# Running key-value sums over a group's chunks accumulated by TensorE in PSUM

## The chip, the cores and the metric

One Trainium2 chip, all 8 cores, one program on each. The time of a run is the device time of the slowest core in microseconds (us). Engines by their names in the profile: PE is TensorE, DVE VectorE, ACT ScalarE, POOL GpSimd, SP SyncE, which issues the DMAs; PEld is PE's weight load.

## What is computed

One transformer block over two sequences of 2048 tokens of width 256: a modulated layer norm, chunked linear attention with 16 heads of width 16, a residual, then a second modulated norm and a gated feed-forward with ternary weights. What bears on the change is the attention, cut to:

```python
def step(carry, inp):
    S, Z = carry
    qi, ki, vi, gi = inp              # one chunk of 64 tokens
    S = S + jnp.einsum('bhtd,bhte->bhde', ki, vi)
    Z = Z + ki.sum(axis=2)
    num = jnp.einsum('bhtd,bhde->bhte', qi, S)
    den = jnp.einsum('bhtd,bhd->bht', qi, Z)[..., None] + 1e-06
    return ((S, Z), gi * num / den)
_, out = lax.scan(step, (S0, Z0), (qc, kc, vc, gc))
```

The queries of a chunk see the sum of key-value products over all chunks up to and including their own.

## The kernel before

Four cores share a sequence; each owns 512 tokens and recomputes from the 1536 others (masked where they come later) only what its prefix needs. Tokens go in 8 groups of 256: 6 prefix groups, then the 2 own groups, i = 0 and 1. A group has two tiles s of 128 tokens, a tile two chunks c of 64, so an own group has four chunks.

For prefix groups the kernel makes keys (`rot` and `neg` by VectorE's `rotate`, POOL's `add_rope`, ScalarE's `exp`, VectorE's `elu_one` into `k_pre`) and sums keys times normed inputs in PSUM (`sum_prefix`, L1241). `prefix_state` (L1284) turns this into the state before the core's first own token, and `mask_prefix` (L873) masks it into `pre_state`. For an own group there are also values `v_ext` (L543, 64 columns of values and 4 of ones per quad of heads), a gate (L549) and queries `q_t` (L554). `sum_kv(i)` (L1261) forms for each chunk, half h and u of the features one product of 64 tokens by 64 by 68 in PSUM, 16 per group; those of c=0 and c=1 go to two banks. `mask_state` (L868) masks a bank into `kv_m[:, c]`, leaving the heads' own blocks. Then POOL's `add_state` (L375) adds the four chunks one after another into `state[:, j+1] = state[:, j] + kv_m`, over both groups, so that `state` holds running sums. `numerator_states(i)` (L1303) multiplies queries with `state`, `numerator(i)` (L1315) adds queries times `pre_state` in the same PSUM, and `gate_num` and `divide` on VectorE finish.

Every engine runs a queue in an order that is written out by hand at the end of its block, with semaphores for what it needs from others. Around the change these orders are:
- PE: ... `turn_queries(0)`, `sum_prefix(3)`, `mean_magnitudes`, `project_unit(7, "k")`, `sum_kv(0)`, `sum_prefix(4)`, `sum_prefix(5)`, `project_unit(7, "q")`, `prefix_state`, `mod_columns` (L1127, products of one column), `numerator_states(0)`, `numerator(0)`, `project_values(1)`, `turn_output(0, 0)`, `turn_output(0, 1)`, `sum_kv(1)`, `project_gate(1)`, `project_output(0, .)`, `turn_queries(1)`, a filler product, `numerator_states(1)`, `numerator(1)`, ...
- POOL: ... `add_rope(6)`, `add_rope(7)`, `output_split`, four `add_state(0, .)`, `add_rope(8)`, `add_rope(9)`, four `add_state(1, .)`, `bias_residual(1)` (L393), `inverse_std` (L399), ...
- DVE: ... `elu_one(6)`, `mask_state(0, 0)`, `elu_one(7)`, `mask_state(0, 1)`, `ternary(0)`, `rotate(8)`, `ternary(1)`, `mask_prefix`, `rotate(9)`, ..., `gate_num(0, .)`, `divide(0, .)`, `elu_one(8)`, `ternary(2)`, `mask_state(1, .)`, `attention_low(0, .)`, ...
- ACT: ... `values(1)`, `attention_high(0, 0)`, `exp(9)`, `attention_high(0, 1)`, `gate_tanh(1)`, `load_silu` (L602), `queries(1)`, ...

Projections (L1196, L1198, L1200) are products of 128 rows by 128 columns; `sum_offsets` begins with one of 2 rows (L1137). A product of two float32 operands is two records in the trace, one of float16 is one.

Of the kernel before, what the change touches and what calls it, by code (L numbers as in the profile page):

```python
# [17 lines left out]
ALU = mybir.AluOpType  # L18
ACT = mybir.ActivationFunctionType

P = 128
# [4 lines left out]
CS = 64  # L26
# [64 lines left out]
def block_kernel(nc, x, small_t, c_rows_t, rope_t, w_mod_a, w_mod_b, w_k, w_vqg, b_attn, w_out, b_out, w_up, w_gate, w_down,  # L91
                 mask_t, out):
    ctx = ExitStack()
    with ctx:
        def sb(name, shape, dt=F32):
            return ctx.enter_context(nc.sbuf_tensor(name, shape, dt))
# [77 lines left out]
        kv_m = sb("kv_m", [P, 2, TILES * DC, QW])  # L174
        state = sb("state", [P, 1 + OG * CH, DC, QW])
# [153 lines left out]
        def _(pool):  # L329
# [13 lines left out]
            nc.gpsimd.memset(state[:, 0], 0.0).then_inc(const_made, 1)  # L343
# [22 lines left out]
            def add_state(i, n):  # L366

                s, c = n // 2, n % 2
                pool.wait_ge(kv_masked, 2 * i + min(n, 1) + 1)
                j = CH * i + n  # L370
                if j:
                    pool.wait_ge(state_made, j)
                else:
                    pool.wait_ge(const_made, 4)
                nc.gpsimd.tensor_tensor(state[:, j + 1], state[:, j], kv_m[:, c, DC * s:DC * (s + 1)], ALU.add).then_inc(state_made, 1)  # L375
# [53 lines left out]
            add_state(0, 0)  # L429
            add_state(0, 1)  # L430
            add_state(0, 2)
            add_state(0, 3)
            add_rope(8)
            add_rope(9)
            add_state(1, 0)
            add_state(1, 1)
            add_state(1, 2)
            add_state(1, 3)
# [15 lines left out]
        def _(act):  # L454
# [84 lines left out]
            def values(i):  # L539

                act.wait_ge(v_projected, i + 1)
                act.wait_ge(const_made, 5)
                nc.scalar.activation(v_ext[:, i, :, :, 0:QF], by_tile(VALUE).rearrange("p s (h v) -> p s h v", v=QF), ACT.Copy,  # L543
                                     scale=S_O / S_QKVG).then_inc(v_copied, 1)
# [142 lines left out]
        def _(dve):  # L687
# [119 lines left out]
            def value_weights():  # L807
# [4 lines left out]
                dve.wait_ge(const_made, 5)  # L812
# [273 lines left out]
        def _(pe):  # L1086
# [159 lines left out]
            def sum_kv(i):  # L1246
# [41 lines left out]
            def numerator_states(i):  # L1288

                pe.wait_ge(q_copied, i + 1)  # L1290
                pe.wait_ge(state_made, CH * (i + 1))
                if i == 0:
                    pe.wait_ge(kv_masked, 2)
                else:
                    pe.wait_ge(num_gated, 2 * i)
                    pe.wait_ge(x1_made, TILES * i)
                for s in range(TILES):
                    for h in range(DC):
                        for u in range(2):
                            f = slice(QF * u, QF * (u + 1))  # L1300
                            for c in range(2):
                                toks = slice((2 * s + c) * CS, (2 * s + c + 1) * CS)
                                nc.tensor.matmul(ps_num[u][CS * c:CS * (c + 1), DC * s + h], q_t[f, i, h, toks],  # L1303
                                                 state[f, 1 + CH * i + 2 * s + c, h], start=s == 0 and h == 0, stop=False, skip_group_check=True)

            def numerator(i):

                pe.wait_ge(pre_masked, 1)
                for s in range(TILES):
                    for h in range(DC):  # L1310
                        for u in range(2):
                            f = slice(QF * u, QF * (u + 1))
                            for c in range(2):
                                toks = slice((2 * s + c) * CS, (2 * s + c + 1) * CS)
                                last = nc.tensor.matmul(ps_num[u][CS * c:CS * (c + 1), DC * s + h], q_t[f, i, h, toks],  # L1315
                                                        pre_state[f, h], start=False, stop=True, skip_group_check=True)
# [210 lines left out]
```

## Time and profile before

| | before |
|---|---|
| median of 2 runs | 106.59 us (106.39 to 106.79) |
| the profiled execution, its own time | 107.67 us |
| its span on the slowest core, core 3 | 105.9 us |
| spans of the eight cores | 99.4 to 105.9 us |
| busy share PE, DVE, ACT, POOL | 88%, 75%, 57%, 45% |
| mean granted PE clock, core 3 (all cores) | 0.931 (0.931 to 0.983) |

The span runs from the first to the last instruction of a core. A granted clock of 1.0 is 2.4 GHz, 0.5 is 1.2 GHz. The busy time of PE counts overlapping matmuls once, with modelled ends, so starts are safer to read than durations.

### The profile page before, as it was taken

The page shows a single profiled execution, that of the slowest core. Times are in us where ns is not written, and L with a number is a line of the kernel's source. Part 1 is how long each engine was busy: PE and PEld are TensorE (multiplying, and loading weights), DVE is VectorE, ACT ScalarE, POOL GpSimd, SP SyncE. Part 2 cuts the span into 40 slices and gives each one's busy share as a digit, 9 for nine tenths or more (in the row PEclk, how much of TensorE's full clock was granted, in tenths as well). Part 3 has the DMA queues.
Part 4 walks back from the last instruction along what each step waited for, and adds up shares of the span by engine and source line. Part 5 has one row for each costly group of instructions (what it writes and reads, how often), then busy time and mean ns, then how long its engine had stood idle before and what let it go on. Part 6 is the DMA issues. An engine that isn't in the chain of part 4 may idle for free.

```text
span 105.9 us, 2261 instructions; the slowest of 8 cores (99.4 to 105.9 us)
## 1 busy us (share of the span) xinstructions
PE 92.7 (88%) x845; PEld 79.4 (75%) x845; DVE 79.2 (75%) x198; ACT 60.5 (57%) x112; POOL 47.4 (45%) x65
## 2 busy tenths in 40 slices
PE   5916935999999999999999999998878999999960
PEld 5905815788598996888878898687766988888850
DVE  0483419995999999998979963988799992992261
ACT  4314192468999997998890440378060485566000
POOL 6040320013456538768766854049200407099360
PEclk9997695569999999999999995799999999999998
DMA  2899999998999500000000000000000000000005
GB/s 53 190 174 240 219 222 280 364 330 226 260 316 294 181 16 6 0 0 0 0 0 6 0 0 9 0 0 0 9 0 0 0 6 0 0 0 0 6 1 197
DMA packets 5407, 9.55 MB, mean 90 GB/s; under 512 B 402, under 2 KB 2962, under 8 KB 5396
## 3 DMA queue, kind: packets, MB, share of 16 engines
q1 hardware_dynamic: 5396, 9.40, 31.4%
q8 instruction: 7, 0.11, 0.5%
q14 instruction: 4, 0.03, 0.2%
HBM read 8.87 MB, written 0.52 MB: 89 GB/s over the span
## 4 chain that ended last, share of the span: by engine, by line
PE 65%; DMA 11%; DVE 9%; ACT 6%; SPq 3%; issue 3%; POOL 1%
DMA x_sb<-in_x 11%; PE bank L1241 8%; PE bank L1373 7%; PE bank L1374 7%; PE bank L1196 5%; PE bank L1198 5%; PE bank L1200 5%; PE bank L1091 4%; PE bank L1393 3%; PE bank L1166 3%; PE bank L1391 3%; PE bank L1204 3%; PE bank L1127 2%; PE bank L1153 2%; PE bank L1303 2%
## 5 line engine op out<-in xcount | busy, mean ns | idle before, releaser
L363 POOL TENSOR_TENSOR rot<-rot,neg 128x512 f32<-128x512 f32 x10 | 14.7, 1471 | 9.4 <-DVE neg L723 9.4
L1091 PE MATMUL bank<-mean_mat 128*128 128x128 f32 x78 | 15.3, 368 | 1.2 <-POOL mean_mat L334 1.2
L1198 PE MATMUL bank<-wa_lo,n_hi 128*128 128x256 f16 x56 | 15.7, 280 | 0.0
L1091 PEld LDWEIGHTS bank<-mean_mat 128*128 128x128 f32 x78 | 14.6, 282 | 1.5 <-POOL mean_mat L334 1.2
L1196 PE MATMUL bank<-wa_hi,n_hi 128*128 128x256 f16 x56 | 15.7, 280 | 0.0
L1200 PE MATMUL bank<-wa_hi,n_lo 128*128 128x256 f16 x56 | 15.7, 280 | 0.0
L1373 PE MATMUL bank<-n_hi,w 128*128 128x256 f16 x64 | 14.1, 273 | 0.3 <-DVE n_lo L934 0.3
L1374 PE MATMUL bank<-n_lo,w 128*128 128x256 f16 x64 | 14.1, 273 | 0.0
L353 POOL TENSOR_TENSOR rstd<-var_s,minus_half 128x4 f32<-128x4 f32 (+1 forms) x5 | 5.2, 1047 | 19.3 <-DVE var_s L702 19.2
L404 POOL TENSOR_TENSOR hid_lo<-n 128x512 f16<-128x512 f32 x7 | 8.9, 1298 | 6.2 <-ACT n L597 6.2
L1166 PE MATMUL bank<-small,n 128*128 128x128 f32 x32 | 5.9, 308 | 6.2 <-ACT n L566 4.7
L1241 PE MATMUL bank<-k_pre,n 128*128 128x256 f32 x48 | 11.1, 381 | 0.1
L1241 PEld LDWEIGHTS bank<-k_pre,n 128*128 128x128 f32 x48 | 8.9, 190 | 1.8 <-issue 0.5
L693 DVE BATCH_NORM_STATS2 stats<-x_sb 128x6 f32<-128x256 f32 x16 | 5.9, 413 | 4.8 <-DMA x_sb<-in_x 4.8
L1166 PEld LDWEIGHTS bank<-small,n 128*128 128x128 f32 x32 | 3.9, 154 | 7.4 <-issue 3.3
L566 ACT ACTIVATE n<-x_sb,offset,rstd 128x256 f32<-128x256 f32 x16 | 8.4, 597 | 1.6 <-POOL offset L357 1.6
L592 ACT ACTIVATE n<-bank,silu_scale 128x512 f32<-128x512 f32 x8 | 5.5, 682 | 6.4 <-PE bank L1374 5.6
L525 ACT ACTIVATE n_hi<-bank,ca_scale 128x256 f16<-128x256 f32 x16 | 6.6, 475 | 3.9 <-DVE ca_scale L755 3.6
L859 DVE SCALAR_TENSOR_TENSOR w<-wf,thr,w 128x1024 f16<-128x1024 f32 x6 | 8.6, 1438 | 0.0
L375 POOL TENSOR_TENSOR state<-state,kv_m 128x136 f32<-128x136 f32 x8 | 5.4, 669 | 7.3 <-DVE kv_m L868 6.5
L941 DVE SCALAR_TENSOR_TENSOR n<-n,bank 128x512 f32<-128x512 f32 x8 | 5.5, 685 | 3.6 <-PE bank L1374 2.1
L721 DVE TENSOR_TENSOR rot<-bank,rope 128x512 f32<-128x512 f32 x10 | 6.9, 686 | 1.3 <-PE bank L1204 1.2
(150 smaller groups left out, 220.1 us busy)
## 6 DMA issues: line engine op xcount, KB each, us to landing
x_sb<-in_x SPq DMA_DIRECT2D x8, 256.0 KB, 10.3
wf<-in_w_up SPq DMA_DIRECT2D x1, 1024.0 KB, 12.1
wf<-in_w_gate SPq DMA_DIRECT2D x1, 1024.0 KB, 14.2
wmod_b<-in_w_mod_b SPq DMA_DIRECT2D x1, 1024.0 KB, 16.1
wf<-in_w_down SPq DMA_DIRECT2D x1, 1024.0 KB, 17.5
wa<-in_w_vqg SPq DMA_DIRECT2D x1, 768.0 KB, 10.8
wmod_a<-in_w_mod_a SPq DMA_DIRECT2D x2, 256.0 KB, 9.6
wa<-in_w_k SPq DMA_DIRECT2D x1, 256.0 KB, 8.0
```

Source lines behind the costliest of these rows:

```text
L363: nc.gpsimd.tensor_tensor(pairs(rot[:, u % 2]), pairs(rot[:, u % 2]), pairs(neg[:, u % 2])[:, :, ::-1], ALU.add)\
L404: nc.gpsimd.tensor_tensor(hid_lo[:, i, 2 * p:2 * p + 2], hid[:, p], hid_hi[:, i, 2 * p:2 * p + 2], ALU.subtract)\
L566: nc.scalar.activation(n1[:, t], x_sb[:, t], ACT.Identity, scale=rstd[:, m:m + 1], bias=offset[:, m:m + 1])\
L859: nc.vector.scalar_tensor_tensor(w3_cut[n], wf_cut[n], thr[:, n // 2:n // 2 + 1], w3_cut[n], ALU.is_gt, ALU.mult).then_inc(ternary_made, 1)
L1091: nc.tensor.matmul(bank[b][:, 0:P], mean_mat[:], mean_mat[:], start=True, stop=True)
L1166: last = nc.tensor.transpose(dst[:, c], src[:, c * P:(c + 1) * P], ident)
L1196: nc.tensor.matmul(dst[:, s], n1_hi[:, g, c, toks], wa_hi[:, c, cols], start=s == 0 and c == 0, stop=False, skip_group_check=True)
L1198: nc.tensor.matmul(dst[:, s], n1_hi[:, g, c, toks], wa_lo[:, c, cols], start=False, stop=False, skip_group_check=True)
L1200: nc.tensor.matmul(dst[:, s], n1_lo[:, g, c, toks], wa_hi[:, c, cols], start=False, stop=False, skip_group_check=True)
L1241: last = nc.tensor.matmul(ps_m[:, c], n1[:, TILES * g + s, c * P:(c + 1) * P], k_pre[:, n % 2, s], start=n == 0 and s == 0 and c == 0, sto ...
L1373: nc.tensor.matmul(dst[:, e], w[:, c, ee], h2_hi[:, i, c], start=c == 0, stop=False)
L1374: last = nc.tensor.matmul(dst[:, e], w[:, c, ee], h2_lo[:, i, c], start=False, stop=c == DC - 1)
```

## The change

PE makes the running sums inside a group itself. For tile s and chunk c the product over the chunk's own 64 rows is replaced by products accumulated in PSUM: one of all 128 rows for each earlier tile t, then one of the rows 0 to 64(c+1) of tile s. `kv_m` now holds running sums, one buffer per group, and `numerator_states` reads it directly. `state` and its eight adds and the memset of its first entry are gone. For group 1, one POOL add makes `later_state`, the sum of `pre_state` and group 0's last running sum, and `numerator(1)` uses it in place of `pre_state`.

```diff
-            def add_state(i, n):
-                s, c = n // 2, n % 2
-                pool.wait_ge(kv_masked, 2 * i + min(n, 1) + 1)
-                j = CH * i + n
-                ...
-                nc.gpsimd.tensor_tensor(state[:, j + 1], state[:, j], kv_m[:, c, DC * s:DC * (s + 1)], ALU.add).then_inc(state_made, 1)
+            def add_state():
+                pool.wait_ge(kv_masked, 2)
+                pool.wait_ge(pre_masked, 1)
+                nc.gpsimd.tensor_tensor(later_state[:], pre_state[:], kv_m[:, 0, 1, DC:2 * DC], ALU.add).then_inc(state_made, 1)
 ...
             output_split()
-            add_state(0, 0)
-            ... (four calls)
             add_rope(8)
             add_rope(9)
-            add_state(1, 0)
-            ... (four calls)
+            add_state()
             bias_residual(1)
 ...
             def mask_state(i, c):
-                if i:
-                    dve.wait_ge(state_made, CH * i)
-                nc.vector.tensor_tensor(kv_m[:, c], ps_kv[i][c], mask[:], ALU.mult).then_inc(kv_masked, 1)
+                nc.vector.tensor_tensor(kv_m[:, i, c], ps_kv[i][c], mask[:], ALU.mult).then_inc(kv_masked, 1)
 ...
             def sum_kv(i):
                 for s in range(TILES):
                     for h in range(DC):
                         for u in range(2):
+                            f = slice(h * P + u * QF, h * P + (u + 1) * QF)
                             for c in range(2):
-                                r = slice(CS * c, CS * (c + 1))
-                                f = slice(h * P + u * QF, h * P + (u + 1) * QF)
-                                last = nc.tensor.matmul(ps_kv[i][c][QF * u:QF * (u + 1), DC * s + h], k_own[r, i, s, f],
-                                                        v_ext[r, i, s, 2 * h + u], start=True, stop=True)
+                                dst = ps_kv[i][c][QF * u:QF * (u + 1), DC * s + h]
+                                for t in range(s):
+                                    nc.tensor.matmul(dst, k_own[:, i, t, f], v_ext[:, i, t, 2 * h + u], start=t == 0, stop=False)
+                                r = slice(0, CS * (c + 1))
+                                last = nc.tensor.matmul(dst, k_own[r, i, s, f], v_ext[r, i, s, 2 * h + u], start=s == 0, stop=True)
 ...
             def numerator_states(i):
-                pe.wait_ge(state_made, CH * (i + 1))
-                if i == 0:
-                    pe.wait_ge(kv_masked, 2)
-                else:
+                pe.wait_ge(kv_masked, 2 * (i + 1))
+                if i:
 ...
-                                                 state[f, 1 + CH * i + 2 * s + c, h], ...
+                                                 kv_m[f, i, c, DC * s + h], ...
 ...
             def numerator(i):
-                pe.wait_ge(pre_masked, 1)
+                base = later_state if i else pre_state
+                pe.wait_ge(state_made if i else pre_masked, 1)
 ...
-                                                        pre_state[f, h], ...
+                                                        base[f, h], ...
```

With the memset gone, the waits for `const_made` 5 become waits for 4.

## Rows read from the trace of the kernel before

**Rows 1.** The page: busy time per engine, the chain's shares by engine.

```profile
PE 92.7 (88%) x845; PEld 79.4 (75%) x845; DVE 79.2 (75%) x198; ACT 60.5 (57%) x112; POOL 47.4 (45%) x65
...
PE 65%; DMA 11%; DVE 9%; ACT 6%; SPq 3%; issue 3%; POOL 1%
```

**Rows 2.** Timeline, core 3, PE and PEld: start, us, engine, line, tile, idle.

```profile
55.03 0.70 PE L1261 MATMUL bank<-v_ext,k_own 64*64 64x68 f32 x32
...
63.58 0.97 PE L1303 MATMUL bank<-state,q_t 64*64 64x68 f32 x32
...
68.68 0.70 PE L1261 MATMUL bank<-v_ext,k_own 64*64 64x68 f32 x32 [0.25 <-ACT v_ext L543]
...
55.85 3.32 PEld L1241 LDWEIGHTS bank<-k_pre,n 128*128 128x128 f32 x16 [0.25 <-DVE k_pre L743]
...
69.31 0.10 PEld L1196 LDWEIGHTS bank<-wa_hi,n_hi 128*128 128x128 f16 x1
...
73.70 0.56 PEld L1303 LDWEIGHTS bank<-state,q_t 64*64 64x64 f32 x32 [0.68 <-ACT q_t L554]
...
74.17 0.57 PEld L1315 LDWEIGHTS bank<-pre_state,q_t 64*64 64x64 f32 x32
```

**Rows 3.** Timeline, core 3, POOL.

```profile
56.32 3.63 POOL L375 TENSOR_TENSOR state<-state,kv_m 128x136 f32<-128x136 f32 x4 [1.15 <-DVE kv_m L868]
...
59.91 2.25 POOL L363 TENSOR_TENSOR rot<-rot,neg 128x512 f32<-128x512 f32 x1
...
63.38 1.27 POOL L363 TENSOR_TENSOR rot<-rot,neg 128x512 f32<-128x512 f32 x1 [1.22 <-DVE neg L723]
...
69.97 2.58 POOL L375 TENSOR_TENSOR state<-state,kv_m 128x136 f32<-128x136 f32 x4 [5.32 <-DVE kv_m L868]
...
72.51 1.26 POOL L393 TENSOR_TENSOR x_sb<-x_sb,bo_gated 128x512 f32<-128x512 f32 x1
```

**Rows 4.** Timeline, core 3, VectorE and ScalarE.

```profile
67.20 0.68 DVE L743 SCALAR_TENSOR_TENSOR k_own<-rot,neg 128x512 f32<-128x512 f32 x1
...
74.95 0.17 DVE L881 TENSOR_SCALAR den<-bank 128x16 f32<-128x16 f32 x1 [0.73 <-PE bank L1315]
...
68.03 0.60 ACT L543 ACTIVATE v_ext<-bank 128x512 f32<-128x512 f32 x1 [4.55 <-PE bank L1204]
...
71.06 0.60 ACT L549 ACTIVATE gate_t<-bank 128x512 f32<-128x512 f32 x1 [0.70 <-PE bank L1204]
...
73.07 0.58 ACT L554 ACTIVATE q_t<-bank 128x512 f32<-128x512 f32 x1
```

**Rows 5.** Timeline, core 3, PEld around prefix_state and mod_columns.

```profile
61.02 0.60 PEld L1284 LDWEIGHTS bank<-wv_sum,m_sum 128*64 128x64 f32 x16 [0.21 <-issue]
...
61.70 1.86 PEld L1127 LDWEIGHTS bank<-silu_c,wmod_b 128*128 128x128 f32 x16
```

**Rows 6.** Timeline, core 0, PE: the product of 2 rows and its followers.

```profile
19.40 0.28 PE L1137 MATMUL bank<-b_split,pick_b 2*128 2x256 f16 x1
...
19.61 0.28 PE L1141 MATMUL bank<-wa_hi,sa_rows_hi 128*128 128x256 f16 x1
...
19.73 0.27 PE L1142 MATMUL bank<-wa_lo,sa_rows_hi 128*128 128x256 f16 x1
```

**Rows 7.** Windows and timeline, core 3; timeline, core 1; page's clock slices, core 0.

```profile
63.40:67.30 3.90, 3.90 (x77) 3.20 (x77) 2.03 (x11) 0.09 (x1) 1.26 (x1) 0.56 0.03 6
...
65.38 0.40 PE L1196 MATMUL bank<-wa_hi,n_hi 128*128 128x256 f16 x1
...
67.28 0.28 PE L1196 MATMUL bank<-wa_hi,n_hi 128*128 128x256 f16 x1
...
62.90 0.70 PE L1303 MATMUL bank<-state,q_t 64*64 64x68 f32 x32
...
64.01 0.28 PE L1196 MATMUL bank<-wa_hi,n_hi 128*128 128x256 f16 x1
...
PEclk9998558999999999999999985999999999999998
```

More of the change, by code:

```diff
@@ L173, in block_kernel @@
         q_t = sb("q_t", [P, OG, DC, GT])
-        kv_m = sb("kv_m", [P, 2, TILES * DC, QW])
-        state = sb("state", [P, 1 + OG * CH, DC, QW])
+        kv_m = sb("kv_m", [P, OG, 2, TILES * DC, QW])
+        later_state = sb("later_state", [P, DC, QW])
         pre_state = sb("pre_state", [P, DC, QW])
@@ L342, in _ @@
             pool.wait_ge(picks_made, 4)
-            nc.gpsimd.memset(state[:, 0], 0.0).then_inc(const_made, 1)
             nc.gpsimd.memset(v_ext[:, :, :, :, QF:QW], 1.0).then_inc(const_made, 1)
@@ L364, in add_rope @@
                   .then_inc(rope_added, 1)
-            def add_state(i, n):
-                s, c = n // 2, n % 2
-                pool.wait_ge(kv_masked, 2 * i + min(n, 1) + 1)
-                j = CH * i + n
-                if j:
-                    pool.wait_ge(state_made, j)
-                else:
-                    pool.wait_ge(const_made, 4)
-                nc.gpsimd.tensor_tensor(state[:, j + 1], state[:, j], kv_m[:, c, DC * s:DC * (s + 1)], ALU.add).then_inc(state_made, 1)
+            def add_state():
+                pool.wait_ge(kv_masked, 2)
+                pool.wait_ge(pre_masked, 1)
+                nc.gpsimd.tensor_tensor(later_state[:], pre_state[:], kv_m[:, 0, 1, DC:2 * DC], ALU.add).then_inc(state_made, 1)
             def output_weights():
@@ L541, in values @@
                 act.wait_ge(v_projected, i + 1)
-                act.wait_ge(const_made, 5)
+                act.wait_ge(const_made, 4)
                 nc.scalar.activation(v_ext[:, i, :, :, 0:QF], by_tile(VALUE).rearrange("p s (h v) -> p s h v", v=QF), ACT.Copy,
@@ L811, in value_weights @@
                 dve.wait_ge(wv_bias_made, 1)
-                dve.wait_ge(const_made, 5)
+                dve.wait_ge(const_made, 4)
                 dve.wait_ge(s_wvqg, 16)
@@ L1290, in numerator_states @@
                 pe.wait_ge(q_copied, i + 1)
-                pe.wait_ge(state_made, CH * (i + 1))
-                if i == 0:
-                    pe.wait_ge(kv_masked, 2)
-                else:
+                pe.wait_ge(kv_masked, 2 * (i + 1))
+                if i:
                     pe.wait_ge(num_gated, 2 * i)
@@ L1303, in numerator_states @@
                                 nc.tensor.matmul(ps_num[u][CS * c:CS * (c + 1), DC * s + h], q_t[f, i, h, toks],
-                                                 state[f, 1 + CH * i + 2 * s + c, h], start=s == 0 and h == 0, stop=False, skip_group_check=True)
+                                                 kv_m[f, i, c, DC * s + h], start=s == 0 and h == 0, stop=False, skip_group_check=True)
             def numerator(i):
-                pe.wait_ge(pre_masked, 1)
+                base = later_state if i else pre_state
+                pe.wait_ge(state_made if i else pre_masked, 1)
                 for s in range(TILES):
@@ L1315, in numerator @@
                                 last = nc.tensor.matmul(ps_num[u][CS * c:CS * (c + 1), DC * s + h], q_t[f, i, h, toks],
-                                                        pre_state[f, h], start=False, stop=True, skip_group_check=True)
+                                                        base[f, h], start=False, stop=True, skip_group_check=True)
                 last.then_inc(num_made, 1)
```

6 lines of the change are left out of this document (removed).

## Prediction, written before the changed kernel was timed

> **What bounds the kernel now.** I read five views: the page, the granted clocks, the chain of waits, the timeline engine by engine between 54 and 76 us, and the matmul and weight-load rows for the tile shapes. The page gives TensorE (PE) 88% of the span and the chain gives it 65%; GpSimd (POOL) is busy 45% and holds 1% of the chain [rows 1]. A change that moves work from POOL to PE therefore moves it from an engine with air to the one that sets the end, unless the POOL work stood in a wait of PE. It did not, in either group:
>
> Group 0: `sum_kv(0)` starts at 55.03 and the prefix sum behind it at 55.85, released by VectorE's `k_pre` [rows 2]. From there PE's timeline has no gap up to `numerator_states(0)` at 63.58, nor behind it [rows 2, 7]. POOL's four adds ran from 56.32 to 59.95, so they were over 3.6 us before PE asked for them [rows 3].
>
> Group 1: the work is a single file. ScalarE's `v_ext` at 68.03 releases `sum_kv(1)` at 68.68; the gate projection starts at 69.31 and releases `gate_t` at 71.06; then a table load and `q_t` at 73.07; `numerator_states(1)` starts at 73.70, and the profile puts its wait on `q_t` [rows 2, 4]. POOL's four adds ended at 72.55, about 1.1 us before [rows 3]. So the eight adds are hidden, while every 0.1 us on `sum_kv` is 0.1 us on the path.
>
> **What the change removes.** Eight adds of 0.67 us and one memset leave POOL. Rope add 8 could start when its multiplies are done, 0.3 us earlier than 59.91 at most, but what it leads to on VectorE is the `k_own` at 67.20, behind the first group's division, and that ends at 67.88 against the 68.63 of `v_ext` [rows 3, 4]: nothing on the path. The residual bias (72.51) moves to about 65 and the inverse deviations behind it could start 0.7 us earlier; what they feed is queued behind `gate_num(1)`, which starts at 74.95 [rows 3, 4]. Value: 0. The two masks of group 1 no longer wait for `state_made`, which was complete at 59.95, before `sum_kv(1)` begins [rows 2, 3]: 0. No DMA moves.
>
> **What it adds off the path.** One POOL add (0.67) behind rope add 9, which ends at 64.65; its inputs are the masks behind `sum_kv(0)` and `prefix_state`, whose products end near 55.7 and 61.7, and are there by then [rows 2, 3, 5]. It is done near 65.3, is needed by `numerator(1)` at 74.2 [rows 2], and has the bias and the inverse deviations queued behind it with that same air: 0. The numerators keep their records, 32 and 32 per group, in the same shapes.
>
> **What it adds on the path.** `sum_kv` has per group 16 products now, each of two records, so 32, all in 64x64 tiles. After: in tile s=0, 4 of 64 rows and 4 of 128; in s=1, 8 of 128 rows (t=0) and then 4 of 64 and 4 of 128. That is 24 products, 48 records: 16 more. Two prices decide.
>
> The record: `numerator_states(1)` loads from 73.70 and `numerator(1)` from 74.17, same shape: 32 records over four tiles, 8 per tile, in 0.47, so 0.059 per record in its own tile [rows 2]. `prefix_state` is the nearest row for 128x64: 16 records, 8 per column tile, in 0.68 from its first load to the next shape's (61.02 to 61.70) [rows 5], so a record there costs about the same, and only two run side by side instead of four. So I keep 0.059.
>
> The Trainium skill, page TensorE: Matmul & The Clock Gate, section Packing small matmuls, says that a weight load overlaps a running matmul only when the row groups differ, and its section on LDWEIGHTS puts 64 columns at 53 ns; as an estimate that would add 40 x 0.053 = 2.1 us a group, 4.2 in all. `prefix_state`, all of whose records use all rows, does not bear it out: its 0.68 leaves no room for exposed loads.
>
> The change of tile shape: `sum_kv(1)` takes 0.63 from its first load to the next shape's, 68.68 to 69.31 [rows 2, 5]. Less 0.47 that is 0.16 for one change. `prefix_state` gives 0.68-0.47 = 0.21. At a matmul of 2 rows beside those of 128, with equal columns, the next one starts 0.21 later where the step is else 0.12: 0.09 for a change in rows alone [rows 6]. So the changes of shape that this trace shows cost 0.09 to 0.21, and height alone is enough. The new `sum_kv` alternates 64x64 and 128x64: 8 runs in s=0 (the last joined by the first of s=1, in the other column tile), then 64, 128, four times. 16 runs with 16 changes counting the exit. On the longest tile of each run stand 2 records in 12 runs and 4 in 4: 40 records.
>
> Length: 40 x 0.059 = 2.36, plus 16 x 0.14 = 2.24, is 4.60. I take 0.14, near the 0.16 of the same type and columns, and a little under since that row also staggers four tiles. With 0.09 it is 3.80, with 0.21 it is 5.72. Less today's 0.63 a group grows by 3.97 (3.2 to 5.1). Two groups: 7.94; less the hidden 0.19 in group 0, where PE would be free at 55.66 and waits for `k_pre` until 55.85: **+7.75** (+6.2 to +10.0). Everything after shifts alike: `kv_m`, `o_lo` and the gate projection keep their distances, since all start from the end of `sum_kv`.
>
> The Trainium skill, page TensorEngine Tiling (Array Packing), section Tiling Modes, says that a change of tiling mode, and not merely of tile, drains TensorE. By it each of the alternations pays; without it the sum is the second rival's. For the 2-row product the trace agrees, with 0.21 against 0.12.
>
> **The clock.** On core 3 PE fell from 2.4 to 1.2 GHz (granted mean 0.56 in 63.4 to 67.3), after small tiles and one-column products from 61.03 on [rows 7, 5]. Price: the two numerators took 63.58 to 65.38, 1.80, against 62.90 to 64.01, 1.11, on core 1 at full clock [rows 7]; and the nine matmuls from 65.38 to 67.28 took 1.90 where 9 steps of 0.12 are 1.08 [rows 6, 7]. Together 1.5. Core 0 fell at the same work too, in its slices with 8 and 5 [rows 7]. Two stretches of 4.6 us of small products with empty changes are more of that kind. The kernel's time is the slowest of eight cores, so I expect one fall more on the core that ends last, anywhere from none to two: **+1.5** (0 to +3.0).
>
> **Sum.** The profiled execution took 107.67 with its span of 105.9, 1.08 above the median of the two runs, 106.59; one fall of 1.5 is in it, and I add to the median: 106.59 + 7.75 + 1.5 = **115.8 us**, about 9% slower.
>
> **Rivals.**
> - The forecast itself, shape changes dear and one fall more on the last core: 115.8, chance 0.40.
> - *The same without a new fall of the clock*: 114.3, chance 0.28; nothing in the rows orders the two but that core 1 did the old small work without a fall and core 3 did not.
> - *Alternating heights changes nothing; only the side-by-side tiles are lost.* 24 records in each column tile, all through the upper rows: 24 x 0.059 + 0.16 = 1.58 a group, +0.95 twice, less 0.19: +1.7, 108.3, within 2%. For it: no row has 64x64 directly next to 128x64. Against it: the 2-row rows. Chance 0.12.
> - *A change of height costs only the exposed load*, 0.16-0.09 = 0.07: 16 x 0.07 + 2.36 = 3.48, +2.85 twice less 0.19: +5.5, 112.1. For it: part of 0.16 must be the first load, which nothing covers. Against it: with 0.09 shown for height alone, both parts should be paid. Chance 0.12.
> - *Not slower: the array packs the 48 records as tightly as the 32*, 0.02 each on average, 0.95 a group, +0.3 twice less 0.19, with up to 0.3 back if POOL's lighter load lets VectorE run freer (two equal rope adds took 2.25 and 1.27 [rows 3], so the two engines' work does bear on each other). 106.7. It decides if the product of 128 rows cost no second row tile; then both ends meet at no change. The eight adds would have to be what `numerator_states` waits for to give more, and [rows 2, 3] speak against it. Chance 0.08.
>
> **How the numbers follow.** Faster by over 2% (about what a measurement of this kernel tells from no change): 0.03, out of the last rival. Within 2%: 0.05 of it, and 0.12 of the second, 0.17. Slower: 0.40, 0.28 and 0.12, 0.80. The range leaves out the two cheap cases (0.2), starts under the third at 110.5, and reaches 119.0: 106.59 + 10.0 + 1.5 = 118.1, or both falls on the central sum, 117.3, with a little over.
>
> **What would show it.** Right: `sum_kv` with 48 records lasting 4 to 5 us in both groups, gaps between runs; prefix sums shifted by 3.8; `numerator_states(0)` 3.8 and `numerator_states(1)` 7.75 later with `q_t` still its releaser; POOL down by some 4.7 us with nothing moved; PE's share of the chain up. Wrong: `sum_kv` under 2 us (second rival); `numerator(1)` waiting for POOL's add; or the clock rows equal to those before, which takes the 1.5 away.

## The result and the profile after

| | before | after |
|---|---|---|
| median of all executions | 106.9 us (106.22 to 107.86, 10) | 117.43 us (114.08 to 118.29, 11) |
| ratio, with its 95% interval | | 1.0705 (1.0625 to 1.0784) |
| the profiled execution, its own time | 107.67 us | 114.08 us |
| its span on the slowest core | 105.9 us, core 3 | 112.3 us, core 2 |
| busy share PE, DVE, ACT, POOL | 88%, 75%, 57%, 45% | 89%, 70%, 54%, 38% |

Slower. The ratio puts the change at +7.5 us on 106.9 (+6.7 to +8.4), which is 114.4 us. It is made of undisturbed executions; the median of all eleven is 3 us higher, because in most of them the core that ended last had a granted clock near 0.92, and the experiment `e7_change_again` shows in one of those what is behind such a number.

The page of after, its busy time, its clock slices and the chain, against [rows 1]:

```profile
PE 99.4 (89%) x877; PEld 84.2 (75%) x877; DVE 79.1 (70%) x198; ACT 60.7 (54%) x112; POOL 42.3 (38%) x57
...
PEclk9996785599999999999999999999999999999998
...
PE 70%; DVE 10%; DMA 10%; SPq 3%; issue 2%; ACT 2%
```

POOL gave up 5.1 us and eight instructions net; PE took 6.7 us and 32 records, and its share of the chain went from 65% to 70%. POOL's 1% of the chain is gone, and the time rose by more than that.

The timeline of after, core 2, PEld and PE from the first `sum_kv` (now L1247 for the product of an earlier tile and L1249 for the tile's own) to the second group's numerators (L1288), against [rows 2, 5]:

```profile
54.66 1.96 PEld L1249 LDWEIGHTS bank<-v_ext,k_own 64*64 64x64 f32 x15 [0.21 <-issue]
...
56.76 0.19 PEld L1249 LDWEIGHTS bank<-v_ext,k_own 64*64 64x64 f32 x2
...
57.02 0.20 PEld L1247 LDWEIGHTS bank<-v_ext,k_own 128*64 128x64 f32 x4
57.13 0.46 PEld L1249 LDWEIGHTS bank<-v_ext,k_own 128*64 128x64 f32 x4
57.66 0.20 PEld L1247 LDWEIGHTS bank<-v_ext,k_own 128*64 128x64 f32 x4
...
59.32 3.32 PEld L1226 LDWEIGHTS bank<-k_pre,n 128*128 128x128 f32 x16
...
64.50 0.60 PEld L1271 LDWEIGHTS bank<-wv_sum,m_sum 128*64 128x64 f32 x16 [0.21 <-issue]
...
67.05 0.70 PE L1288 MATMUL bank<-kv_m,q_t 64*64 64x68 f32 x32
...
70.46 0.66 PE L1151 MATMUL bank<-small,o 128*128 128x128 f32 x4 [0.59 <-DVE o L877]
71.11 2.07 PE L1249 MATMUL bank<-v_ext,k_own 64*64 64x68 f32 x15
...
75.73 0.10 PEld L1181 LDWEIGHTS bank<-wa_hi,n_hi 128*128 128x128 f16 x1
...
80.12 0.70 PE L1288 MATMUL bank<-kv_m,q_t 64*64 64x68 f32 x32 [0.49 <-ACT q_t L541]
```

`sum_kv(0)` lasts from 54.66 to 59.32, 4.66 us, and `sum_kv(1)` from its first load at 71.07 to 75.73, again 4.66. In the second tile the pattern repeats every 0.64 us (57.02, 57.66): four products, three of all rows and one of 64, which makes two changes of height. (A row of the timeline names the shape of its first record, so the one at 57.13 holds two records of 64 rows as well.) Inside a run the loads in one tile start 0.055 to 0.06 us apart; across a change the next load starts 0.204 to 0.208 later. The two records at 56.76 and the next run at 57.02 have one such step of each kind between them. The numerators of group 1 still wait for `q_t`, as in [rows 2].

To see where the time went I took the distance between the first records of the same pieces of PE's program, core by core, so that a core's earlier start or end doesn't enter. At full clock they agree within 0.03 us on all cores, but for the last one on core 0 of before, which is 0.3 longer:

| from, to | before | after | difference |
|---|---|---|---|
| `sum_kv(0)`, `prefix_state` | 6.00 | 9.83 | +3.83 |
| `prefix_state`, `numerator_states(0)` | 2.55 | 2.55 | 0 |
| `numerator_states(0)`, `sum_kv(1)` | 3.70 | 4.02 | **+0.32** |
| `sum_kv(1)`, `numerator_states(1)` | 5.05 | 9.04 | +3.98 |
| from there to the first up projection | 7.14 | 7.14 | 0 |
| from there to the end | 25.02 | 25.02 | 0 |

The sum is +8.13. The profiled spans differ by 6.4: core 3 of before had a fall of the clock at its numerators that makes the third distance 5.10 (63.58 to 68.68 in [rows 2]), core 2 of after had none, which gives 8.13 less 5.10 plus 3.70, and its `sum_kv(0)` began 0.37 earlier (54.66 against 55.03): 8.13 - 1.40 - 0.37 = 6.36.

Two of the three terms are `sum_kv`, as forecast. The third, 0.32, was not forecast. It lies between the numerators and the first turn of the output, and VectorE and POOL show it. First the timeline of before, core 1, at full clock (its `numerator_states(0)` starts at 62.90, [rows 7]):

```profile
65.24 0.69 DVE L892 TENSOR_TENSOR o<-gated,rden 128x256 f32<-128x256 f32 x2
...
65.98 0.66 PE L1166 MATMUL bank<-small,o 128*128 128x128 f32 x4 [0.27 <-DVE o L892]
66.63 0.70 PE L1261 MATMUL bank<-v_ext,k_own 64*64 64x68 f32 x32
```

and the timeline of after, core 2, of the same place:

```profile
69.39 1.01 DVE L877 TENSOR_TENSOR o<-gated,rden 128x256 f32<-128x256 f32 x2
...
68.09 0.47 POOL L369 TENSOR_TENSOR later_state<-pre_state,kv_m 128x136 f32<-128x136 f32 x1
68.52 1.27 POOL L387 TENSOR_TENSOR x_sb<-x_sb,bo_gated 128x512 f32<-128x512 f32 x1
```

The division starts 2.34 us behind `numerator_states(0)` in both (65.24 less 62.90, 69.39 less 67.05). But its pair of instructions takes 1.01 instead of 0.69, and the turn that waits for the first starts at 3.41 instead of 3.08. The residual bias on POOL, which has moved up, is in flight from 68.52 to 69.79 and so lies over the first 0.40 us of the division.

### The profile page after: what moved, and what is told of

Read it like the earlier page. It is cut to its first block, busy times and chain, and to the rows that moved or that the text cites. A ratio compares the mean times of both kernels' runs of the same rounds, so it can differ in the third digit from the quotient of the medians.

```text
span 112.3 us, 2308 instructions; the slowest of 8 cores (108.4 to 112.3 us)
## 1 busy us (share of the span) xinstructions
PE 99.4 (89%) x877; PEld 84.2 (75%) x877; DVE 79.1 (70%) x198; ACT 60.7 (54%) x112; POOL 42.3 (38%) x57
## 4 chain that ended last, share of the span: by engine, by line
PE 70%; DVE 10%; DMA 10%; SPq 3%; issue 2%; ACT 2%
DMA x_sb<-in_x 10%; PE bank L1226 8%; PE bank L1359 6%; PE bank L1249 6%; PE bank L1360 6%; PE bank L1181 5%; PE bank L1183 5%; PE bank L1185 5%; PE bank L1076 4%; PE bank L1151 4%; PE bank L1379 3%; PE bank L1377 3%; PE bank L1189 3%; PE bank L1247 2%; PE bank L1112 2%
## 5 line engine op out<-in xcount | busy, mean ns | idle before, releaser
L393 POOL TENSOR_TENSOR rstd<-var,minus_half 128x1 f32<-128x1 f32 x4 | 2.3, 581 | 18.2 <-DVE var L898 18.2
L1249 PE MATMUL bank<-v_ext,k_own 64*64 64x68 f32 (+1 forms) x64 | 8.6, 239 | 0.0
```

The lines of the kernel that those rows point to most:

```text
L1249: last = nc.tensor.matmul(dst, k_own[r, i, s, f], v_ext[r, i, s, 2 * h + u], start=s == 0, stop=True)
```

## The experiments

Two theories stood for the +8: the changes of tile height (64 against 128 rows) inside `sum_kv`, or the products of full height themselves, which can only run two side by side, and of which there are 8 more a group. Their times and ratios, with the sum of the differences of the distances above at full clock:

| | median, us | ratio (95%) | distances, us | ratio less 1, in us |
|---|---|---|---|---|
| e1_grouped | 108.5 | 1.0143 (1.0022 to 1.0265) | +2.4 | +1.5 |
| e2_full_rows | 108.83 | 1.0173 (1.0009 to 1.0336) | +2.8 | +1.9 |
| e3_alternate_only | 115.29 | 1.0789 (1.0610 to 1.0968) | +6.9 | +8.5 |
| e4_no_running_sums | 106.74 | 1.007 (1.002 to 1.012) | +0.3 | +0.7 |
| e5_folded_prefix | 105.8 | 0.9967 (0.992 to 1.0013) | -0.4 | -0.4 |
| e6_half_grouped | 111.91 | 1.0543 (1.0450 to 1.0635) | +5.8 | +5.8 |
| e8_bias_held | 106.19 | 1.0025 (0.9973 to 1.0077) | 0 | +0.3 |
| e9_bias_early | 105.9 | 0.9954 (0.9897 to 1.0011) | 0 | -0.5 |
| e11_grouped_bias_held | 107.98 | 1.0192 (1.0091 to 1.0294) | +2.1 | +2.1 |

The kernel before had a median of 107.21 beside e1 to e4, 106.74 beside e5 to e7, 106.65 beside e8 and e9, and 107.31 beside e10 and e11. The last column is the ratio less one times that. e10 was run once, without a ratio, and e7 is the change itself. The distances repeat to some hundredths of a us; the ratios, with half widths of 0.5 to 2 us, can't show terms of 0.3, so those are read from the distances.

### The same products, sorted by height

```diff
-                            for c in range(2):
-                                ...
-                                for t in range(s):
-                                    nc.tensor.matmul(dst, k_own[:, i, t, f], v_ext[:, i, t, 2 * h + u], start=t == 0, stop=False)
-                                r = slice(0, CS * (c + 1))
-                                last = nc.tensor.matmul(dst, k_own[r, i, s, f], v_ext[r, i, s, 2 * h + u], start=s == 0, stop=True)
+                            product(0, s, s, h, u, slice(0, CS), s == 0 and h == 0, s == 0)
+                for h in range(DC):
+                    for u in range(2):
+                        product(0, 1, 0, h, u, slice(0, P), False, True)
+                for s in range(TILES):
+                    for h in range(DC):
+                        for u in range(2):
+                            for t in range(s + 1):
+                                last = product(1, s, t, h, u, slice(0, P), t == 0, t == s)
```

`product(c, s, t, h, u, rows, start, stop)` is the one matmul of chunk c of tile s with the keys and values of tile t.

> The changed kernel with the same 24 products per group in sum_kv, in another order: all eight of 64 rows first, then all sixteen of 128 rows, so that the tile shape changes twice per group in place of sixteen times. Theory 1 (a change of shape costs 0.14 to 0.2 us, a record 0.059 in its column tile): 24 x 0.059 + 2 x 0.17 = 1.75 us for sum_kv, 1.1 us over the kernel before in each group, less 0.19: about 109.0 us, some 5 us under the changed kernel. Theory 2 (products of full height are dear in themselves, whatever their order): nothing moves, 114.4 us, sum_kv stays at 4.6 us.

Measured: 108.5 us, 1.0143 (1.0022 to 1.0265). The timeline of core 2, PEld:

```profile
54.53 1.70 PEld L1243 LDWEIGHTS bank<-v_ext,k_own 64*64 64x64 f32 x48 [0.21 <-issue]
56.30 3.32 PEld L1226 LDWEIGHTS bank<-k_pre,n 128*128 128x128 f32 x16
...
68.05 1.73 PEld L1243 LDWEIGHTS bank<-v_ext,k_own 64*64 64x64 f32 x48 [0.20 <-issue]
69.85 0.10 PEld L1181 LDWEIGHTS bank<-wa_hi,n_hi 128*128 128x128 f16 x1
```

The same 48 records and the same arithmetic take 1.77 and 1.80 us instead of 4.66: the order alone was worth 2.9 us a group. (The row names the shape of its first record; 32 of the 48 have 128 rows.)

### The alternation alone, in the kernel before

```diff
-                                r = slice(CS * c, CS * (c + 1))
+                                r = slice(0, CS * (c + 1))
```

> The kernel before with one edit: the product of a tile's second chunk in sum_kv takes the rows 0 to 128 in place of 64 to 128 (so POOL's sums count a first chunk twice). Still 32 records per group, POOL's eight adds in place, but 64 and 128 rows alternate: 16 runs of 2 records. Theory 1: 16 x (2 x 0.059 + 0.14) = 4.1 us for sum_kv, 3.5 us more per group, less 0.19: 113.7 us. Theory 2 (a price per record, 4.6 us for 48): at most 3.1 us for 32, 111.6 us; and if only the full height counts, less.

Here the chunk c=1 takes all 128 rows of its tile, so its bank holds both chunks' products and the running sums count the first twice: same 32 records, but the height changes with every product. Measured: 115.29 us, 1.0789 (1.0610 to 1.0968). The timeline of core 1, PEld:

```profile
49.19 4.10 PEld L1261 LDWEIGHTS bank<-v_ext,k_own 64*64 64x64 f32 x32 [0.21 <-issue]
53.37 5.01 PEld L1241 LDWEIGHTS bank<-k_pre,n 128*128 128x128 f32 x16
...
60.23 0.60 PEld L1284 LDWEIGHTS bank<-wv_sum,m_sum 128*64 128x64 f32 x16 [0.21 <-issue]
```

4.18 us against 0.63 for the same number of records. So the price is of the change of height and not of more work. Nor is it of the change of bank from product to product, which before has as well. As an estimate, 16 runs of 2 records, 32 x 0.059 = 1.89 of 4.18, leave 2.29 for 16 changes, **0.143 us each**. The change itself gives 4.66 less 40 x 0.059 = 2.36, so 2.30 for 16: 0.144. The single loads show the same without the division: in `sum_kv(1)` on core 0 of this run the 16 steps from a product's first record to its second are 0.055 us each, and the 15 steps from one height to the other 0.204 to 0.208, some 0.15 more.

The Trainium skill, page TensorEngine Tiling (Array Packing), section Tiling Modes, says that TensorE is drained when the tiling mode is changed, and not when only the tile is; e1 and the change agree with it, with 2 changes at 1.77 us and 16 changes at 4.66 for the same records, and so does e3, with 4.18 in place of 0.63.

The second row of the fence shows more: the prefix sum behind it takes 5.01 us to load instead of 3.32. The windows of the same core (start and end, length, busy time of PE, PEld, DVE, ACT, POOL with their instructions, granted clock, DMA share, GB/s):

```profile
49.20:53.50 4.30, 4.30 (x34) 3.16 (x34) 0.78 (x3) 0.57 (x2) 0.14 (x1) 1.00 0.02 4
53.50:56.90 3.40, 3.40 (x9) 2.68 (x10) 3.40 (x6) 0.00 (x0) 2.61 (x3) 0.50 0.00 0
```

Behind 4.2 us of alternating small products at 2.4 GHz the clock fell to 1.2 GHz for 3.4 us, and the distance to `prefix_state` is 11.04 instead of the 9.35 of cores without the fall: +1.7. In this execution five cores (1 to 5) fell at the end of `sum_kv(0)` or behind it, and five (1, 4, 5, 6, 7) at `sum_kv(1)`, where one fall costs 1.45 (10.0 against 8.57). The one on core 6, which began 3.1 us into `sum_kv(1)` and lasted 6.8 us, costs 2.8. The expected 113.7 had no such fall, and 115.3 is 1.6 above it; that the falls make this difference fits in size, but no run separates it.

### All rows everywhere

```diff
-                                r = slice(0, CS * (c + 1))
+                                r = slice(0, P)
```

> The changed kernel with every product of sum_kv taken over all 128 rows; the running sum of the first chunk of a tile then holds its second chunk too, which leaves out the order of the two. Same 48 records in the same order, no change of height left. Theory 1: 24 x 0.059 + 0.21 = 1.63 us for sum_kv, 108.7 us in all. Theory 2 (full height is what costs): sum_kv at 4.6 us or more, 114.4 us or more.

In the changed kernel: 24 products of all rows and no other height; the first chunk of each tile then contains the second as well. Measured: 108.83 us, 1.0173 (1.0009 to 1.0336). The timeline of core 2, PEld, around `sum_kv(0)`:

```profile
53.95 0.60 PEld L1249 LDWEIGHTS bank<-v_ext,k_own 128*64 128x64 f32 x16 [0.21 <-issue]
...
55.92 3.32 PEld L1226 LDWEIGHTS bank<-k_pre,n 128*128 128x128 f32 x16
```

1.97 us, far from 4.66, so full height as such is not the cost. It is 0.34 more than the 1.63 that I had worked out from 24 records in a column tile at 0.059 and one exit. The first 16 records take 0.60 for their loads, as `prefix_state` does, so the excess is in the second tile, where eight records in a row go to the same column tile. The single loads there show up to five steps of 0.059 in a row, with none in the other column tile between them, where elsewhere two loads start within one such step. An order that alternates the column tiles was not tried.

The Trainium skill, page TensorE: Matmul & The Clock Gate, section Packing small matmuls, says that a weight load is pulled ahead of running matmuls where the row groups don't conflict, or into the background weight buffer. All records here have the same rows, and 16 of them in two column tiles took 0.60 us of loads at a stretch, where 16 steps of 0.059 one after another would be 0.94. So the two column tiles worked side by side though the row groups were the same, and of the two grounds that the page names the first is not what allowed it; whether the second did is not shown.

### Half of it sorted

```diff
+                for c in range(2):
+                    for h in range(DC):
+                        for u in range(2):
+                            product(c, 0, 0, h, u)
+                for h in range(DC):
+                    for u in range(2):
+                        for c in range(2):
+                            for t in range(2):
+                                last = product(c, 1, t, h, u)
```

> The changed kernel with the products of the first tile of a group sorted by height, those of the second tile left as they are: the same 48 records, 10 runs of one shape in place of 16. Theory 1: the longest column tile of the runs has 4, then 6 records, then 2 and 4 in turn four times: 34 x 0.059 + 10 x 0.14 = 3.4 us for sum_kv, 1.2 us per group under the changed kernel, so 112.0 us. If only the count of records or the height mattered: 4.65 us and 114.4 us.

Ten runs in place of 16, the records unchanged. Measured: 111.91 us, 1.0543 (1.0450 to 1.0635). The timeline of core 1, PEld:

```profile
54.76 3.37 PEld L1244 LDWEIGHTS bank<-v_ext,k_own 64*64 64x64 f32 x48 [0.21 <-issue]
58.20 3.32 PEld L1226 LDWEIGHTS bank<-k_pre,n 128*128 128x128 f32 x16
```

3.44 us. With 2, 10 and 16 changes the same 48 records take 1.77, 3.44 and 4.66: the cost per change is 0.21 between the first two and 0.20 between the last two. That is a straight line, and it is steeper than 0.144, since a change also ends the side-by-side work of the run before it: the records on the longest tile, added up run by run, are 24, 34 and 40. With them 34 x 0.059 + 10 x 0.143 gives the 3.44. So 0.144 is the price of a change where the records are counted run by run, and 0.2 is what one change fewer saves in this kernel.

### The change without its running sums

```diff
-                                for t in range(s):
-                                    nc.tensor.matmul(dst, k_own[:, i, t, f], ...)
-                                r = slice(0, CS * (c + 1))
+                                r = slice(CS * c, CS * (c + 1))
```

> The changed kernel with the 16 products of 64 rows per group of the kernel before in sum_kv; the running sums inside a group are left out. This is the part of the change that takes the eight adds away from POOL, alone. Theory 1 (the adds were hidden): 106.9 us, the same as before within 0.3 us, sum_kv 0.63 us. Rival (the adds or the waits for them stood on the path): 0.5 to 1 us under the kernel before.

Everything else of the change stays, POOL's queue above all; each chunk's own sum stands in place of the running sum. Measured: 106.74 us, 1.007 (1.002 to 1.012). The timeline of core 1:

```profile
62.84 0.70 PE L1286 MATMUL bank<-kv_m,q_t 64*64 64x68 f32 x32
...
66.90 0.70 PE L1247 MATMUL bank<-v_ext,k_own 64*64 64x68 f32 x32
...
65.18 1.01 DVE L877 TENSOR_TENSOR o<-gated,rden 128x256 f32<-128x256 f32 x2
...
64.31 1.27 POOL L387 TENSOR_TENSOR x_sb<-x_sb,bo_gated 128x512 f32<-128x512 f32 x1
```

Removing the eight adds brings no gain: `sum_kv` is back at 0.66 us, and the time is not below that of before. The 0.3 of the other term is still there: from 62.84 to 66.90 are 4.06 us between matmuls (3.73 in before, 62.90 to 66.63), with the division at 1.01. So that term belongs to POOL's side of the change and not to `sum_kv`. Two things on that side can do it: the bias add that lies over the division, or the reads of the new buffers.

### The bias held back

```diff
             add_state()
+            pool.wait_ge(kv_masked, 3)
             bias_residual(1)
```

> The kernel of e4_no_running_sums (the changed kernel with the old 16 products per group, the running sums left out) with one more line: POOL waits for the first mask of group 1 before it runs bias_residual(1). In e4 that add moved ahead and ran beside VectorE's division of group 0, whose two instructions took 1.01 us where the kernel before has 0.69, and sum_kv(1) began 4.02 us after numerator_states(0) in place of 3.70 on cores at full clock. Theory 3 (the moved POOL add slows the division, which stands on the path through turn_output): division back to 0.69, that distance back to 3.70, 0.3 us less in all. Rival (the distance comes from something else in the change, such as the source of the numerators): it stays at 4.02.

The kernel of e4 with the bias add behind group 1's first mask. Measured: 106.19 us, 1.0025 (0.9973 to 1.0077). The timeline of core 0:

```profile
63.81 0.70 PE L1287 MATMUL bank<-kv_m,q_t 64*64 64x68 f32 x32
...
67.54 0.70 PE L1248 MATMUL bank<-v_ext,k_own 64*64 64x68 f32 x32
...
66.15 0.69 DVE L878 TENSOR_TENSOR o<-gated,rden 128x256 f32<-128x256 f32 x2
...
69.06 1.27 POOL L387 TENSOR_TENSOR x_sb<-x_sb,bo_gated 128x512 f32<-128x512 f32 x1 [3.75 <-DVE kv_m L854]
```

With the add gone from beside it the division is 0.69 again and the distance 3.73. The new buffers are cleared; what is left is the place of the add.

### The bias early, in the kernel before

```diff
             add_rope(9)
+            bias_residual(1)
             add_state(1, 0)
```

> The kernel before with one step moved: bias_residual(1) runs on POOL directly after rope add 9, ahead of group 1's four adds. Nothing else. Theory 3: the division of group 0 takes 1.01 us in place of 0.69, sum_kv(1) begins 4.02 us after numerator_states(0) at full clock, and the kernel is 0.3 us slower. Rival: 3.70, no change.

Measured: 105.9 us, 0.9954 (0.9897 to 1.0011). I had expected 4.02 for the distance, and that missed. The timeline of core 2:

```profile
58.38 0.70 PE L1303 MATMUL bank<-state,q_t 64*64 64x68 f32 x32
...
62.11 0.70 PE L1261 MATMUL bank<-v_ext,k_own 64*64 64x68 f32 x32
...
60.71 0.69 DVE L892 TENSOR_TENSOR o<-gated,rden 128x256 f32<-128x256 f32 x2
...
59.41 1.27 POOL L393 TENSOR_TENSOR x_sb<-x_sb,bo_gated 128x512 f32<-128x512 f32 x1
```

The bias add runs from 59.41 to 60.68 and the division starts at 60.71. In the changed kernel the 0.47 us add of `later_state` stands ahead of the bias and pushes it into the division; without it the bias is just done. The miss sharpens the claim: it is not the order in the queue that costs, it is the overlap in time.

### An add in front of the early bias

```diff
             add_rope(9)
+            add_base()
+            bias_residual(1)
```

> The kernel of e5_folded_prefix with bias_residual(1) moved up behind POOL's add of the prefix, so that rope add 9, one add of 0.47 us and the residual bias follow each other as in the changed kernel. In e9 the bias add, with no add ahead of it, ended 0.03 us before the division began and cost nothing. Theory 3: here it ends 0.4 us into the division, whose first instruction takes 0.67 us in place of 0.36, and sum_kv(1) begins 4.02 us after numerator_states(0) on cores at full clock. Rival (something else in the changed kernel lengthens the division): 0.36 and 3.70.

This is the kernel of e5 (below) with the bias moved. One execution: 106.1 us. The timeline of core 0:

```profile
58.41 0.70 PE L1315 MATMUL bank<-state,q_t 64*64 64x68 f32 x32
...
62.47 0.70 PE L1273 MATMUL bank<-v_ext,k_own 64*64 64x68 f32 x32
...
60.75 1.01 DVE L904 TENSOR_TENSOR o<-gated,rden 128x256 f32<-128x256 f32 x2
...
59.45 0.47 POOL L386 TENSOR_TENSOR later_state<-pre_state,state 128x136 f32<-128x136 f32 x1
59.88 1.27 POOL L404 TENSOR_TENSOR x_sb<-x_sb,bo_gated 128x512 f32<-128x512 f32 x1
```

Now the bias is in flight until 61.15, the division starts at 60.75, and the loss is back: 1.01 and 4.06. The first of the two divisions alone takes 0.68 us instead of 0.36; it ends at 61.43, which is 0.28 behind the end of the bias, where most of its own 0.36 still had to be done. A second profile of the change (the section on it is below) has a shorter overlap. There, on core 0, the clock fell at the numerators and the division came later; the timeline:

```profile
67.96 0.78 DVE L877 TENSOR_TENSOR o<-gated,rden 128x256 f32<-128x256 f32 x2
...
66.86 1.26 POOL L387 TENSOR_TENSOR x_sb<-x_sb,bo_gated 128x512 f32<-128x512 f32 x1
```

The bias ends at 68.12, the first division takes 0.44 us and ends at 68.40, again 0.28 behind it. With overlaps of 0.40 and 0.16 us the end keeps the same distance from the end of the bias, so VectorE's instruction waited for it, more than it slowed down. On cores 3, 5 and 7 PE fell at the numerators, the division came after the bias, and it took 0.36: where the old delay exists, the new one is hidden under it.

The Trainium skill, page GPSIMD Engine Reference, section Specifications, says that GpSimd shares its SBUF interfaces with VectorE and contends with VectorE instructions that have two SBUF inputs. The division, `gated` times `rden`, is one, and e8, e9 and e10 agree: 0.36 without the neighbour, 0.68 with it.

### The sum of the prefix folded in, on POOL

```diff
+            def add_base():
+                nc.gpsimd.tensor_tensor(later_state[:], pre_state[:], state[:, CH], ALU.add)
...
             add_rope(9)
+            add_base()
...
             numerator_states(1)
-            numerator(1)
```

> The kernel before, with the one idea of the change that puts work on POOL: POOL adds pre_state to group 0's last state before it runs group 1's four adds, so numerator(1) and its 32 records go, and everything else stays. Theory 1 (POOL has air, PE sets the end, chain of group 1 in single file): the 32 records and their 0.5 us leave the path, nothing waits: 0.4 to 0.6 us under the kernel before, about 106.6 us. Rival (POOL's fifth add makes numerator_states(1) wait for its last state): the add is done near 65.4, four us before group 1's products, so this needs a delay that the trace does not show; then no gain.

One part of the change's idea, taken alone: group 1's adds start from `later_state`, so that `state` holds the prefix already and `numerator(1)` is not needed. Measured: 105.8 us, 0.9967 (0.992 to 1.0013), the distance from `numerator_states(1)` to the first up projection 6.70 in place of 7.14. The fold gives 0.44 us on the path, about the 0.47 of 32 records [rows 2]; the interval of the ratio reaches 1, so the times don't show a gain over the kernel before.

### The best form of the change

The sorted order of e1 and the held bias of e8 together.

> The change in its cheapest form: products sorted by height as in e1_grouped, and the residual bias held until group 1's first mask. Theory 1 and 3 together: 0.3 us under e1_grouped in every core at full clock, about 108.2 us, so still 1.5 us over the kernel before, since 16 more records and two tiles in place of four remain on PE. Rival (the two costs hide each other): as e1_grouped, 108.5 us.

Measured: 107.98 us, 1.0192 (1.0091 to 1.0294). The third distance is 3.70 again, where e1 has 4.02; `sum_kv` is as in e1. With 14 of the 16 changes of height and the overlap of the bias taken out, the change is still 2.1 us slower (1.0 to 3.2): the 16 more records a group, two side by side instead of four, and the two changes left are work on the path that the POOL adds never were.

### The change once more

No edit; this is a second profile of the changed kernel, for the clock.

> The changed kernel once more, on the chip that ran the other arrangements, for its sum_kv and for the clock behind it. Theory 1: sum_kv 4.65 us in both groups on every core, 114.4 us where no fall to 1.2 GHz comes behind sum_kv on the core that ends last, 1.5 us more for each that does; some cores show such a fall in the 4 us behind sum_kv(0) or sum_kv(1), as the kernel before does not. Rival (the stretch of alternating shapes does not bear on the clock): falls only around the numerators of group 0, as in the kernel before.

Median 116.63 us (113.81 to 118.05), the profiled execution 116.79. Windows of its core 2, columns as above:

```profile
70.80:72.90 2.10, 2.10 (x19) 1.52 (x19) 1.13 (x1) 1.67 (x4) 0.00 (x0) 1.00 0.00 0
72.90:79.70 6.80, 6.80 (x47) 5.01 (x44) 2.05 (x5) 0.00 (x0) 0.00 (x0) 0.50 0.00 0
79.70:82.90 3.20, 2.71 (x31) 2.37 (x32) 1.97 (x6) 2.57 (x4) 0.56 (x1) 1.00 0.00 0
```

Its timeline, PE, on core 1, where the clock didn't fall there:

```profile
65.66 2.07 PE L1249 MATMUL bank<-v_ext,k_own 64*64 64x68 f32 x15
...
74.67 0.70 PE L1288 MATMUL bank<-kv_m,q_t 64*64 64x68 f32 x32 [0.49 <-ACT q_t L541]
```

and on core 2:

```profile
70.83 2.07 PE L1249 MATMUL bank<-v_ext,k_own 64*64 64x68 f32 x15
...
82.77 0.70 PE L1288 MATMUL bank<-kv_m,q_t 64*64 64x68 f32 x32 [0.49 <-ACT q_t L541]
```

From `sum_kv(1)` to the numerators are 9.01 us on core 1 and 11.94 on core 2: the clock fell to 1.2 GHz 2.1 us into `sum_kv(1)` and stayed there for 6.8 us. Cores 4 and 7 show the same within 0.1. One such fall costs 2.9 us. I had expected 1.5, and `sum_kv` at 4.65 on every core; on these three it took 6.2 to 6.5. Core 0 fell at the numerators and not in `sum_kv`, and four cores fell at neither. The times of the change spread over 4.5 us, 113.8 to 118.3, which is 2.9 more than the 1.6 of before; that this fall is the cause in each is an inference, since only two of its executions have a profile.

## Why the prediction was right and where it failed

I forecast 115.8 us as the likeliest, a range of 110.5 to 119.0, and slower at 0.80. Both 114.4 (the ratio) and 117.43 (the median) lie in the range. The sum was right in its largest term, and in part by luck in the rest: a cost of 0.32 was missing from it, and the 1.5 for the clock is in neither profile at that size.

- **The adds are hidden.** Held: e4 and e8 have neither the eight adds nor the new products, and are not faster (1.002 to 1.012 and 0.9973 to 1.0077); in e8 every distance is that of before. POOL lost 5.1 us where I wrote some 4.7; its one new add took 0.47 and not 0.67.
- **The place on the path.** Held: both prolongations of `sum_kv` arrive in full at the end, `q_t` remains the releaser, and the distances behind are equal to 0.01 us.
- **The record at 0.059 and the change of shape at 0.14.** Held: 4.66 for a forecast of 4.60, on both groups; e3 and the change give 0.143 and 0.144, and the steps between single loads 0.055 to 0.06 in a run and some 0.15 more across a change. The rivals "height alternation is free" (1.58 a group) and "only the exposed load" (3.48) are out by e3, and "packs as tightly" (0.95) by e1 and e2, whose `sum_kv` take 1.77 and 1.97. The growth was +3.83 in group 0 (forecast 3.97 - 0.19 = 3.78) and +3.98 in group 1 (3.97).
- **"The residual bias (72.51) moves to about 65 ... Value: 0."** This step failed. I asked who waits for the bias and found nobody. I did not ask what would be running beside it in its new place. There it meets VectorE's first division, on the path, and costs 0.32 us (e4, e8, e10). The rows that I read could not show it: on core 3, with the clock fallen at its numerators, the division started at 66.60, and the bias, moved there behind rope add 9 (end 64.65) and an add of 0.47, would have ended near 66.4, as an estimate. On core 1, at full clock, rope add 9 ended at 63.97 and the division started at 65.24, so there the bias would have run until some 65.7, into the division. The sign was on my own list: in the last rival I noted that two equal rope adds took 2.25 and 1.27 [rows 3], and took it only as a chance of a gain.
- **"One fall more on the core that ends last ... +1.5."** The term failed as a single number. In the profiled execution of the change it is not there, and the last core has even lost one: core 3 of before fell at its numerators, core 2 of after did not. The ratio is met by the first rival, the same sum without a new fall (114.3 against 114.4). That it is met to 0.1 is luck: with the distances, +8.13 on its base of 106.59, the rival would have stood at 114.7. In the profiled execution of e7 it is there on three cores, but as 2.9 and not 1.5: the fall begins inside the alternating products and lasts 6.8 us, where I had taken the price of the fall of 3.4 us at the numerators [rows 7]. A term that is 0 in one execution and 2.9 in another is a pair of cases; I gave it one value.
- **The old fall hides the new wait.** On cores whose PE fell at the numerators (three in before, four in after) the third distance is 5.11 in both alike: the division is late there anyway. I had not seen that the falls of before would take part of the new cost.

## What to carry to other kernels

Before products are added to a TensorE stage, write down the shape of the tile of each in issue order and count the changes: at 0.14 us a change, 16 of them cost here as much as the 40 records between them, and sorting the same products by height took 4.66 us down to 1.77. Work that is moved off an engine with air onto the one that sets the end is paid in full: here 2.1 us even in the best order that was tried. When an instruction on GpSimd moves, look not only for who waits for it but for what VectorE is doing with two SBUF operands at that moment.

## What the runs showed of the hardware that I had not expected

- A change of tile height costs 0.143 us at 2.4 GHz with equal columns (64x64 beside 128x64, float32, 68 columns out), whether the neighbours are two records or four; 16 changes take 2.3 us. The loads start 0.055 to 0.06 apart in a run and 0.204 to 0.208 across a change.
- VectorE's 0.36 us division with two SBUF inputs took 0.68 when it started 0.40 us before the end of a 1.27 us GpSimd add (e10), 0.44 when it started 0.16 before it (e7, core 0), and 0.36 when it started 0.03 after it (e9). The first two end 0.28 us behind the add, which looks like a wait for its end and not like a shared rate.
- The fall of the clock is not settled by the program: with the same program, core 1 of e7 ran through `sum_kv(1)` at 2.4 GHz and core 2 fell 2.1 us into it. Falls in `sum_kv` or right behind it are in the profiled executions of e3 and e7, with 16 changes a group, and in none of the runs with ten or fewer; the profiled execution of the change itself, also with 16, has none on any core. At the numerators cores fell with 16, 10 and no changes alike (one to four of the eight in before, the change, e3, e4, e5, e6, e7, e9 and e10), and none in e1, e2, e8 and e11. One profile of each run is too little to say what the changes of height do to the clock.
- `numerator_states(1)` and `numerator(1)` together cost 0.44 us less when the second is dropped (e5), close to the 0.47 between their first loads [rows 2]: the record price holds when records are taken away, too.
